# Low halves of the expert weights on TensorE and ScalarE, the routing tail written out, and the last block's sums accumulated in PSUM

### What is the reference?

```python
def L0(x, e):                       # gathered per batch element: Wi[e], Wo[e], ...
    h = gelu(einsum('bsh,bhi->bsi', x, Wi[e]) + bi[e])         # 128 -> 512
    r = einsum('bsi,bih->bsh', h, Wo[e]) + bo[e] + x
    return layernorm(r) * gamma[e] + beta[e]

def L1(f):                          # stencils along both axes
    df = -(grad(A0*f, 1) + grad(A1*f, 2)) + 0.5*(grad2(B0*f, 1) + grad2(B1*f, 2) + 2*grad_grad(B2*f))
    return maximum(f + df * dt, 0)

def L2(x):
    h = layernorm(x) * ln_g + ln_b
    h = (h - h.mean(1)) * rsqrt(h.var(1) + 1e-8)               # over the tokens
    h = h * gamma_style + beta_style
    probs = softmax(h @ router_w)                              # 8 experts
    gates, idx = top_k(probs, 2); gates /= gates.sum(-1)
    hid = relu(h @ exp_w1[e] + exp_b1[e])                      # 128 -> 512, only the chosen two are needed
    y = sum over the chosen e of gate * (hid @ exp_w2[e] + exp_b2[e])
    return x + y

def L3(x, d):
    hidden = gelu(x @ down_W.T + down_b)                       # 128 -> 32
    hidden = hidden @ expert_W[d].T + expert_b[d] + domain_emb[d]
    x = hidden @ up_W.T + up_b + x
    return layernorm(x) * ln_gamma + ln_beta

out = L3(L2(L1(L0(x))))             # x is 8 x 128 x 128, float32
```

### Which lines change?

The raw weights get eight buffers instead of four, so that all are loaded in one go. The low halves are no longer made by VectorE (8 instructions on 128x1024). TensorE makes each in two pieces of 512 columns in PSUM: 128 times the identity by the raw weights in float32, plus minus the identity by the high half in float16; ScalarE copies each piece from PSUM to float16. The stages after the fourth are written out for every engine, with these 16 pieces between the steps of routing; the scatters of GpSimd are placed anew, and routing gets its own PSUM areas. The high halves are made one stage earlier. In the last block, `x1` and the sum of the two returned rows are added by TensorE in PSUM (products with the identity), transposed and not, in place of VectorE additions. To make room, `hid` shares memory with `tX`, `xp` with `blank`, and `xhat` with `x_tok`.

```diff
-SPLIT_AT = {2: (0, 1, 2), 3: (3, 4), 4: (5, 6), 5: (7,)}
-
-RAW = 4
+HIGH_AT = {1: (0, 1, 2), 2: (3, 4, 5), 3: (6, 7)}
...
+        row_ps = [pair(i) for i in (6, 6, 6, 3)]
+        logit_ps, pos_ps = ([bank[i][:, at:at + 2 * E2].rearrange("p (b e) -> p b e", b=2) for i in (5, 4, 5, 4)] for at in (0, 64))
+        tot_ps = [bank[i][:, 96:96 + E2] for i in (5, 4, 5, 4)]
+        low_ps = [bank[i][:, :] for i in (0, 1, 2)]
...
-            for c in range(RAW):
+            for c in range(2 * C):
                 sp.dma_start(wraw[:, c, :, :], d["expert_weights"][c, :, :, :]).then_inc(S(f"w2_in{c}"), 16)
             sp.wait_ge(S("idx2"), 1)
...
-            for c in range(RAW, 2 * C):
-                sp.wait_ge(S("w_low"), c - RAW + 1)
-                sp.dma_start(wraw[:, c % RAW, :, :], d["expert_weights"][c, :, :, :]
-                             ).then_inc(S(f"w2_in{c % RAW}"), 16)
...
+            def scatter_second(n):
+
+                for k in range(2):
+                    g.indirect_dma_start(paged, bass.IndirectOffsetOnAxis(ap=slots[:, 2 * n + 1, k:k + 1], axis=0),
+                                         rows[:, 2 * n + 1, k, :], None).then_inc(S("scattered"), 16)
+
+            scatter(0, 1)
+            reciprocal_root(2, 2, 2)
+            style_affine(2)
+            reciprocal_root(1, 3, 3)
+            norm_shift(3)
+            scatter_second(0)
+            reciprocal_root(2, 3, 3)
+            style_affine(3)
+            scatter(1)
+            scatter(2)
+            scatter(3)
...
-                act.wait_ge(S(f"w2_in{c % RAW}"), 16 * (c // RAW + 1))
-                a.activation(w16[c][0][:, :, :], wraw[:, c % RAW, :, :], ACT.Copy, scale=SPLIT).then_inc(S("w_high"), 1)
+                act.wait_ge(S(f"w2_in{c}"), 16)
+                a.activation(w16[c][0][:, :, :], wraw[:, c, :, :], ACT.Copy, scale=SPLIT).then_inc(S("w_high"), 1)
...
+                if n1 is not None:
+                    block2_norm(n1)
                 if n2 is not None:
                     block2_style(n2)
 
+            def split_low(first, last):
+
+                for u in range(first, last):
+                    four = slice(4 * (u % 2), 4 * (u % 2) + 4)
+                    act.wait_ge(S("low_ps"), u + 1)
+                    a.activation(w16[u // 2][1][:, four, :].rearrange("p e n -> p (e n)"), low_ps[u % 3], ACT.Copy).then_inc(S("w_low"), 1)
+
+            block2_scale(2)
+            split_low(0, 1)
+            row_high(1)
+            block2_style(2)
+            gates(1)
+            block2_norm(3)
+            split_low(1, 3)
+            block2_scale(3)
+            row_high(2)
+            split_low(3, 4)
+            gates(2)
+            block2_style(3)
+            split_low(4, 6)
+            row_high(3)
+            split_low(6, 7)
+            gates(3)
+            split_low(7, 4 * C)
...
+                if n in (1, 2):
                     pe.wait_ge(S("row_lo"), n)
-                    pe.wait_ge(S("slots"), n)
+                if n >= 2:
+                    pe.wait_ge(S("slots"), n - 1)
...
+            def low_halves(first, last):
+
+                pe.wait_ge(S("gelu"), B)
+                pe.wait_ge(S("r0"), NP)
+                pe.wait_ge(S("idents"), 2)
+                for u in range(first, last):
+                    c, four = u // 2, slice(4 * (u % 2), 4 * (u % 2) + 4)
+                    pe.wait_ge(S("w_high"), c + 1)
+                    if u >= 3:
+                        pe.wait_ge(S("w_low"), u - 2)
+                    mm(low_ps[u % 3], ident_split[:, :], wraw[:, c, four, :].rearrange("p e n -> p (e n)"), stop=False)
+                    mm(low_ps[u % 3], minus_ident[:, :], w16[c][0][:, four, :].rearrange("p e n -> p (e n)"), start=False
+                       ).then_inc(S("low_ps"), 1)
+
+            block1_turn(3)
+            block1_mixed(3)
+            low_halves(0, 1)
+            block2_turn(2)
+            block1_step(3)
+            route_logits(1)
+            low_halves(1, 2)
+            route_places(1)
+            low_halves(2, 3)
+            block2_turn(3)
+            route_logits(2)
+            low_halves(3, 4)
+            route_places(2)
+            low_halves(4, 6)
+            route_logits(3)
+            low_halves(6, 7)
+            route_places(3)
+            adapter_parts()
+            low_halves(7, 9)
...
-            pe.wait_ge(S("w_low"), 2 * C)
-            stay_awake(9, bank[0])
+            low_halves(9, 4 * C)
+            stay_awake(3, bank[3])
...
-            stay_awake(10, bank[1])
             adapter()
-            stay_awake(14, bank[1])
+
+            def first_part_turned(n):
+
+                for b in range(2):
+                    mm(pair(n)[:, b, :], x1[:, 2 * n + b, :], ident, start=b == 0, stop=False)
+
+            def first_part(n):
+
+                mm(pair(4 + n).rearrange("p b n -> p (b n)"), ident, x1[:, 2 * n:2 * n + 2, :].rearrange("p b n -> p (b n)"), stop=False)
+
+            for n in (1, 2, 3):
+                first_part_turned(n)
+            pe.wait_ge(S("y"), PAGES)
+            for n in (0, 1, 2):
+                first_part(n)
+            pe.wait_ge(S("adapt"), 1)
+            first_part_turned(0)
+            first_part(3)
 
             def block3_turn(n):
-                pe.wait_ge(S("x2"), n + 1)
-                if n == 0:
-                    pe.wait_ge(S("adapt"), 1)
+                pe.wait_ge(S("both"), n + 1)
                 for b in range(2):
-                    ins = t.transpose(pair(n)[:, b, :], x2[:, 2 * n + b, :], ident)
+                    ins = mm(pair(n)[:, b, :], both[:, 2 * n + b, :], ident, start=False, stop=b == 1)
                 ins.then_inc(S("x2T_ps"), 1)
+                mm(pair(4 + n).rearrange("p b n -> p (b n)"), ident, both[:, 2 * n:2 * n + 2, :].rearrange("p b n -> p (b n)"),
+                   start=False, stop=False)
...
-            def split_low(c):
-                dve.wait_ge(S("w_high"), c + 1)
-                done(v.scalar_tensor_tensor(w16[c][1][:, :, :], wraw[:, c % RAW, :, :], SPLIT, w16[c][0][:, :, :], ALU.mult, ALU.subtract), "w_low")
...
-                if n1 is not None and s == NP:
-                    block1_update(n1)
-                for c in SPLIT_AT.get(s - 1, ()):
-                    split_low(c)
-                if n2 is not None and s >= NP:
-                    block2_moments(n2)
                 if nr is not None:
                     route_choose(nr)
                 if s == 0:
                 if nr is not None:
                     row_low(nr)
                     row_gate(nr)
-                if n1 is not None and s < NP:
+                if n1 is not None:
                     block1_update(n1)
-                if n2 is not None and s < NP:
-                    block2_moments(n2)
                 if s == 0:
                     grid_copy()
                 if n0 is not None:
                     block1_turned(n0)
+                if n2 is not None:
+                    block2_moments(n2)
                 if nr is not None:
                     route_slots(nr)
                 if s == 1:
                     style_scale()
 
-
+            def route_rest(n):
+
+                row_low(n)
+                row_gate(n)
+                route_slots(n)
+
+            block2_moments(2)
+            block1_update(3)
+            route_choose(1)
+            route_rest(1)
+            block2_moments(3)
+            route_choose(2)
+            route_rest(2)
+            route_choose(3)
+            route_rest(3)
...
-                kept(v.tensor_tensor(x2[:, two, :], yk[:, two, 0, :], x1[:, two, :], ALU.add), "x2a")
-                own("x2a", n + 1)
-                done(v.tensor_tensor(x2[:, two, :], yk[:, two, 1, :], x2[:, two, :], ALU.add), "x2")
+                done(v.tensor_tensor(both[:, two, :], yk[:, two, 0, :], yk[:, two, 1, :], ALU.add), "both")
 
             def block3_sum(n):
-                two = slice(2 * n, 2 * n + 2)
                 dve.wait_ge(S("o3_ps"), n + 1)
-                kept(v.tensor_tensor(r[:, two, :], pair(n), x2[:, two, :], ALU.add), "r3")
-                own("r3", n + 1)
-                moments(3, n, lambda b: r[:, b, :], EPS3)
+                moments(3, n, lambda b: pair(4 + n)[:, b % 2, :], EPS3)
...
```

More of the change, by code:

```diff
@@ L167, in program @@
         tX, tT = sb("tX", [P, 2, 2, 3, P]), sb("tT", [P, 2, 2, 2, P])
+        hid = tX[:, :, :, :, :].rearrange("p a b k n -> p (a b k n)").rearrange("p (d c n) -> p d c n", d=DEEP, n=P)
         m1 = sb("m1", [P, 2, P])
@@ L200, in program @@
             "p (b k w) -> p b k w", b=B, k=2)
-        blank = sb("blank", [P, PAGES, ROW], I32)
+        page_room = sb("page_room", [P, PAGES * ROW], I32)
+        blank = page_room[:, :].rearrange("p (j w) -> p j w", w=ROW)
+        xp = page_room[:, 0:PAGES * P].bitcast(F16).rearrange("p (h t) -> p h t", h=2)
         cmp, cnt = sb("cmp", [P, NP * E2]), sb("cnt", [P, 1])
@@ L205, in program @@
```

(63 more changed lines are left out.)

27 lines of the change are left out of this document (11 added, 16 removed).

### Where does the old version spend its time?

The page is one execution under the profiler, slowest core; times in us unless marked ns, Lnnn a source line. Parts: engine busy times, 40 slices in busy tenths (PEclk is TensorE's granted clock), DMA queues, the critical chain, the costliest instruction groups (busy, mean ns, idle before and its releaser), DMA issues.

```text
span 150.3 us, 2934 instructions
## 1 busy us (share of the span) xinstructions
PE 101.6 (68%) x944; PEld 82.3 (55%) x944; DVE 103.1 (69%) x364; ACT 59.9 (40%) x137; POOL 76.5 (51%) x110
## 2 busy tenths in 40 slices
PE   0489679999296590240403997999999998969700
PEld 0279569898195590130301226998899886624400
DVE  2751085779899929898786217878887884266992
ACT  3008651537943631743300003655665564006510
POOL 8101049858605559448666300457878787300470
PEclk9999999999968559555555559999999999999855
DMA  2999999995466002501011189921101111090013
GB/s 51 336 344 314 402 403 399 361 246 81 27 185 238 2 18 70 194 18 53 18 52 35 37 75 196 131 68 49 43 35 57 43 49 52 35 269 10 0 35 105
DMA packets 20863, 19.29 MB, mean 128 GB/s; under 512 B 11313, under 2 KB 17618, under 8 KB 20850
## 3 DMA queue, kind: packets, MB, share of 16 engines
q1 hardware_dynamic: 14130, 13.60, 31.5%
q0 software_dynamic: 1632, 4.11, 8.9%
q10 hardware_dynamic: 5088, 1.43, 4.3%
HBM read 12.99 MB, written 4.63 MB: 117 GB/s over the span
## 4 chain that ended last, share of the span: by engine, by line
DVE 37%; PE 32%; issue 10%; DMA 9%; POOL 5%; ACT 2%; SPq 2%; DVEq 1%; POOLq 0%
PE bank L605 31%; DVE sb_hid L1181 6%; DVE sb_hlo L1186 5%; DVE sb_w_low L1104 4%; DMA sb_gb<-in_layer_rows 4%; DVE sb_stats L968 3%; POOL paged L404 3%; DMA sb_gb<-returned 2%; DMA returned<-sb_w,sb_page_ends 1%; DMA sb_idx_raw<-in_itok_B 1%; DVE sb_mv L971 1%; ACT sb_hT L481 1%; DVE sb_rows L1040 1%; DVE sb_idx_t L905 1%; POOL sb_rstd L347 1%
## 5 line engine op out<-in xcount | busy, mean ns | idle before, releaser
L431 POOL DMA_INDIRECT returned<-sb_w,sb_page_ends x23 | 26.1, 1134 | 18.9 <-ACT sb_w L562 13.4
L556 ACT ACTIVATE sb_hhi<-sb_hid 128x512 f16<-128x512 f32 x23 | 14.5, 630 | 29.8 <-DVE sb_hid L1181 29.8
L404 POOL DMA_INDIRECT paged<-sb_rows,sb_slots x16 | 17.1, 1071 | 11.2 <-DVE sb_slots L1084 7.6
L347 POOL TENSOR_TENSOR sb_rstd<-sb_veps,sb_minus_half 128x2 f32<-128x2 f32 x16 | 11.5, 722 | 21.1 <-DVE sb_veps L975 21.0
L1181 DVE SCALAR_TENSOR_TENSOR sb_hid<-bank,sb_side 128x512 f32<-128x512 f32 x23 | 15.9, 691 | 8.8 <-PE bank L605 8.3
L605 PE MATMUL bank<-sb_w_high,sb_hhi 128*128 x92 | 16.7, 221 | 3.1 <-DVE sb_hlo L1186 3.1
L605 PE MATMUL bank<-sb_xp,sb_w_high 128*128 128x128 f16 x184 | 17.7, 219 | 0.1
L605 PE MATMUL bank<-sb_w_low,sb_hhi 128*128 x92 | 16.6, 219 | 0.0
L605 PE MATMUL bank<-sb_w_high,sb_hlo 128*128 x92 | 16.6, 219 | 0.0
L605 PE MATMUL bank<-sb_xp,sb_w_low 128*128 128x128 f16 x92 | 16.5, 219 | 0.0
L1186 DVE SCALAR_TENSOR_TENSOR sb_hlo<-sb_hid,sb_hhi 128x512 f16<-128x512 f32 x23 | 15.7, 682 | 0.1
(11 more groups left out here) (178 smaller groups left out, 238.3 us busy)
## 6 DMA issues: line engine op xcount, KB each, us to landing
sb_w<-in_layer_weights SPq DMA_DIRECT2D x8, 514.0 KB, 6.2
sb_wraw<-in_expert_weights SPq DMA_DIRECT2D x8, 512.0 KB, 5.9
sb_gb<-in_layer_rows SPq DMA_DIRECT2D x8, 192.0 KB, 6.6
paged<-sb_blank POOLq DMA_DIRECT2D x1, 1495.0 KB, 13.7
sb_x_tok<-in_x SPq DMA_DIRECT2D x4, 128.0 KB, 4.5
sb_gb<-returned SPq DMA_DIRECT2D x2, 256.0 KB, 3.8
sb_gb<-returned ACTq DMA_DIRECT2D x2, 256.0 KB, 4.3
out<-sb_f SPq DMA_DIRECT2D x4, 128.0 KB, 1.9
```

The lines of the kernel that those rows point to most:

```text
L347: g.tensor_tensor(rstd[:, which, two], veps[:, which, two], minus_half[:, :], ALU.pow).then_inc(S(f"rstd{which}"), 1)
L404: g.indirect_dma_start(paged, bass.IndirectOffsetOnAxis(ap=slots[:, b, k:k + 1], axis=0), rows[:, b, k, :], None).then_inc(S("scattered"), 16)
L431: g.indirect_dma_start(returned, bass.IndirectOffsetOnAxis(ap=page_ends[:, j, 0:1], axis=0), yrow[:, j, :], None).then_inc(S("returned"), 16)
L556: a.activation(hhi[:, j % DEEP, :, :], hid[:, j % DEEP, :, :], ACT.Relu).then_inc(S("hhi"), 1)
```

### How long did it take before?

| what | value |
|---|---|
| time, median of 3 | 152.7 us |
| profiled execution, its own time | 152.79 us |
| its span in the trace | 150.3 us |
| mean granted TensorE clock | 0.834 of full speed |
| PE busy | 101.6 us (68%) |
| DVE busy | 103.1 us (69%) |
| ACT busy | 59.9 us (40%) |
| POOL busy | 76.5 us (51%) |
| chain that ended last | DVE 37%, PE 32%, issue 10%, DMA 9%, POOL 5%, ACT 2% |

### Did it help?

New time over old: 1.028, so slower.

The kernel became slower. It takes 157.01 us (median of 4 runs, 156.65 to 158.3) against 153.08 us before (4 runs, 152.26 to 153.6): ratio 1.028, 95% interval 1.021 to 1.034. The prediction was 146.3 us.

What follows compares the result with a forecast made beforehand. The routing chain up to the last scatter and GpSimd's scatters were taken to set the pages' start: 152.7 - 6.5 (earlier pages) - 0.5 (last block) = 145.7 us, plus 0.6 us for delayed routing, 146.3 us; range 142.5 to 151.0.

Steps and rivals of the forecast that it cites:

- The last nine pieces end near 83 us: TensorE before the pages: pieces raise the clock during routing, so the last nine end about when the pages are back.
- 0.6 us for pieces that hold routing back: Routing on TensorE: 0.6 us added to the sum of 145.7 us for pieces delaying routing.
- The second pair's scatters begin at 60 to 62 us, the last ends at 76 to 78 us: GpSimd in routing: 12 scatters start earlier than 65.60 us and end before 84 us; first page 6.5 us earlier.
- The last block 0.5 us shorter: Last block: a 0.34 us VectorE addition leaves each of four pairs, TensorE gets about 0.4 us more a pair; 0.5 us off.
- The pages keep their pace: Pages, after their start: pace unchanged, so no term in the sum.
- The rival: TensorE up to the pages: half clock, routing products delayed, nine late pieces take 21 us, pages at 96 us, 158 us; slower 0.09.
- TensorE has 20 us of other work: TensorE from 50 to 90 us: about 20 us of other work, beside 16 pieces of 37 us at half clock, 19 at full.

### Why was the prediction wrong?

It forecast 146.3 us; the kernel took 157.0 us, against 153.1 us before.

**The main cause: seven of the sixteen pieces of low halves stood behind the output bias in TensorE's program and ended at 93.2 us, and the pages had to wait for them.** A piece is half of a low half of an expert's weights, made by one float32 and one float16 product of 512 columns. With six of these pieces given back to VectorE, which was idle there, the first page began at 88.1 us instead of 94.1 us and the kernel took 151.8 us; three other edited kernels that kept the late pieces took 156.8 to 157.1 us beside it. With all pieces left on TensorE and only three of them moved ahead of the output bias, the first page began at 87.7 us and the kernel took 152.1 us. The work fitted; its place did not. But neither kernel comes near 146.3 us: with the late pieces out of the way the last scatters and the transposed read hold the pages until 88.1 to 88.9 us, where 83 to 84 us was forecast.

**"The last nine pieces end near 83 us": this is the step that failed by most.** The prices were right: a piece was put at 2.33 us at half clock and 1.17 us at full, and took 2.29 and 1.07 us. The thought that the pieces would raise the clock during routing came true for the most part: it read 1.00, 0.73 and 0.93 in the three stretches of 5 us from 60 to 75 us, where it had been 0.50 in all three. What was overlooked is the order of TensorE's queue. Ahead of the last seven pieces it waits for VectorE's gate shares (2.6 us of recorded waits between 77.3 and 80.15 us), and then it makes the output bias. Right behind this nearly idle stretch the clock fell: 1.00 until 80 us, 0.50 from 81 to 87 us. The bias took 3.01 us, against 1.98 us at full clock, and the first two pieces twice their time. The Trainium skill, "TensorE: Matmul & The Clock Gate", section "HAM oscillation — how this bites in real kernels", tells of a matmul kernel whose waits make the gate throttle the array, so that the work behind each wait starts cold. This trace agrees, with 0.50 behind the wait; so do all six profiles that leave the wait unfilled, while with three pieces in it the clock read 1.00 from 76 to 90 us and the pieces ended near 87 us. How long the low clock lasts differs: with the program up to the pages unchanged and only the old last block put back, the stretch from the bias to the pages took 11.99 us instead of 13.69 us, so 1.7 us of the late start in the profile of the kernel after are not in every run.

**"0.6 us for pieces that hold routing back": too small.** The input of the last pair's routing product was ready at 67.83 us, but two pieces stood ahead of it in TensorE's program, and the clock read 0.50 from 68 to 70 us. The product began at 71.08 us, 3.25 us later, and the chain of waits leads from it through VectorE to the gate shares and the output bias at 80.15 us. No run moved these two pieces, so their share of the time is not shown. In the profile with six late pieces on VectorE the same two ran at full clock, the product waited 1.55 us, and the bias began at 77.49 us.

**"The second pair's scatters begin at 60 to 62 us, the last ends at 76 to 78 us": failed.** They began at 67.47 us and the last one started at 81.70 us. Once begun they ran as forecast, 12 in 15.2 us with no gap of note, but the start was not early. The 3.40 us of low halves did leave VectorE, yet the first routing product came at 45.00 us instead of 41.57 us, and the second pair's slots were ready at 64.21 us, almost where they had been (64.60 us). The style step of the last pair, put ahead of the scatters and counted as a gain, then held them until 67.47 us: 3.1 us from the slots to the first scatter, where it had been 0.8 us. So an earlier start of 5 to 7 us became a later one of 1.9 us. What holds the first routing product back is settled in part. On ScalarE the normalisation of the next pair now stands ahead of the style step that this product needs, and in the chain of waits it costs 0.8 us. The rest isn't the high halves alone, which ScalarE now makes one stage earlier: with them back at their old stages it came at 44.80 us and the time stayed at 157.1 us. Nor is it all in the two scaled identities on GpSimd (1.1 us): with them made early it came 23.3 us behind GpSimd's first root instead of 23.5 us, where the kernel before needs 21.4 us. Some 1.3 us were lost before that root in the profile of the kernel after, and that amount changes from run to run (the root began at 20.3 to 21.9 us in kernels that differ in nothing up to there).

**"The last block 0.5 us shorter": failed, with 2.1 us more.** The additions did leave VectorE, but TensorE now sets this block's pace: from the returned rows to the first moments 8.05 us pass (138.06 to 146.11) instead of 4.69 us to VectorE's first sum (134.00 to 138.69). The added work was put at 0.4 us a pair. Four float32 products of 256 columns alone were 3.3 us busy, 0.8 us a pair; two of them ran at half clock, and at full clock one takes about 0.5 us. In two of six profiles of the new block the clock read 1.00 and TensorE's stretch took 8.30 us instead of 9.92 us, so 1.6 us of the loss are the clock's state, and about 0.5 us are left for the block itself (16.8 against 16.3 us). So even at full clock it was no shorter. With the old last block put back the time was 156.8 us, no better than 157.0 us; its profile shows the low clock too, and 18.9 us for the block. The new block is no gain, and taking it out does not take the slowdown away.

**"The pages keep their pace": right,** 43.9 us against 43.8 us from the first page to the returned rows.

**The rival was right in the outcome and half right in the way.** It said that the clock stays at half, that the pieces delay the routing products, that those left over push the pages to 96 us, and that the kernel takes 158 us. The pages did begin at 94.1 us behind the late pieces, and the last pair's routing product did wait 3.25 us for two others. But the clock was at half only in two stretches, about 68 to 70 us and 81 to 87 us. It got a small chance since the sum treated "TensorE has 20 us of other work" as if the free time could be used anywhere.

### What carries over to other kernels?

When work moves to an engine with free time, place it on that engine's own timeline, instruction by instruction in program order: time that the engine spends waiting is lost unless the moved work stands ahead of the wait. Here three pieces of 1.1 us each, moved ahead of a wait, were worth about 5 us, as much as taking six pieces away. And when one gate in front of a stage is relieved, list the others with their times (here the transposed read behind the last scatter, 88 to 90 us): they bound what can be won, and a new gate behind them turns the gain into a loss.

### What did the runs show of the hardware?

- The granted clock fell to 0.50 after 2.9 us in which TensorE ran only one transpose of 0.30 us (77.3 to 80.15 us), although the stretch before it was busy; under continuous work from 80.15 us on it came back between 87 and 88 us. In two other profiles with the same order of TensorE's work it came back by 86 us. An idle stretch of 2.5 us ahead of the last block was followed by 0.50 in one profile and an idle stretch about as long by 1.00 in another. So a clock penalty of 1 to 2 us comes and goes between runs, and one profile isn't enough to price it.
- The mean granted clock rose from 0.834 to 0.911 and the kernel slowed by 2.8%: a mean clock says nothing of the stretch that binds.
- With the last six pieces on VectorE, TensorE ran its first pages at 0.50 (88 to 93 us) after idling for 3.8 us ahead of them, and the kernel still was 5 us faster than the one with the late pieces.
